# A recurrence laid out by feature instead of by token, in a fused two-layer model

**Profile.** One profiled execution on the slowest core, in us unless ns is written; L12 is line 12 of the kernel. 1 busy time (PEld: TensorE's weight loads), 2 busy tenths in 40 slices (PEclk: granted clock), 3 DMA queues, 4 the chain that ended last, 5 costly groups with the idle time before them and its releaser, 6 DMA issues. The chain is left out here.

```text
span 1145.1 us, 40001 instructions
## 1 busy us (share of the span) xinstructions
PE 988.0 (86%) x12354; PEld 730.8 (64%) x12354; DVE 969.3 (85%) x3522; ACT 751.9 (66%) x1971; POOL 534.7 (47%) x979
## 2 busy tenths in 40 slices
PE   3688888788858999999999999987777789999997
PEld 1355554444537888888878788876666546666664
DVE  1888999999977888888888888859999968888884
ACT  0577777778756676676767677654444457777774
POOL 1777888888842222232222222215555534454451
PEclk9899999999977999999999999989999979999999
DMA  5700000000000000000000000000000000000000
GB/s 196 243 6 6 1 1 0 0 0 0 1 1 2 3 3 1 1 1 1 1 1 0 1 1 3 3 1 1 1 0 0 1 2 19 14 16 14 13 18 18
DMA packets 6758, 17.00 MB, mean 15 GB/s; under 512 B 2630, under 2 KB 5606, under 8 KB 5862
## 3 DMA queue, kind: packets, MB, share of 16 engines
q1 hardware_dynamic: 6080, 15.69, 4.1%
q10 hardware_dynamic: 576, 0.13, 0.1%
HBM read 12.25 MB, written 3.05 MB: 13 GB/s over the span
## 5 line engine op out<-in xcount | busy, mean ns | idle before, releaser
L1321 DVE TENSOR_TENSOR e_weighed<-e_hidden,bank 128x372 f32<-128x372 f32 x512 | 271.5, 532 | 38.7 <-ACT e_hidden L1270 24.5
L1270 ACT ACTIVATE e_hidden<-bank,consts 128x372 f32<-128x372 f32 x512 | 256.6, 572 | 69.9 <-PE bank L1180 68.3
L1205 PE MATMUL bank<-e_weighed,consts 128*64 128x186 f32 x2048 | 185.2, 321 | 1.3 <-DVE e_weighed L1321 1.2
L1180 PE MATMUL bank<-e_xt,w_hi 128*64 128x372 f16 x1024 | 166.4, 324 | 0.0
L313 POOL TENSOR_TENSOR norm_parts<-normed,norm_parts 93x256 f16<-93x256 f32 x128 | 87.0, 680 | 169.6 <-DVE norm_parts L295 167.7
L1180 PE MATMUL bank<-e_xt,w_lo 128*64 128x372 f16 x1024 | 166.2, 323 | 0.0
L1205 PEld LDWEIGHTS bank<-e_weighed,consts 128*64 128x64 f32 x2048 | 152.0, 137 | 12.2 <-DVE e_weighed L1321 3.6
L262 POOL TENSOR_TENSOR rstd<-var_eps,neghalf 93x4 f32<-93x4 f32 x128 | 129.0, 1008 | 10.0
L258 POOL TENSOR_TENSOR var_eps<-variances,eps 93x4 f32<-93x4 f32 x128 | 28.2, 220 | 209.7 <-DVE variances L246 201.7
L220 DVE BATCH_NORM_STATS2 stats<-residual 93x6 f32 (+1 forms) x512 | 84.0, 209 | 19.8 <-DMA residual<-tokens 19.5
L832 POOL TENSOR_TENSOR a_kmask<-a_k,consts 128x752 f32<-128x752 f32 x64 | 91.3, 1447 | 19.7 <-ACT a_k L733 19.3
(11 more groups left out here) (219 smaller groups left out, 2589.3 us busy)
## 6 DMA issues: line engine op xcount, KB each, us to landing
pixels<-in_x SPq DMA_DIRECT2D x4, 1536.0 KB, 8.7
out<-residual SPq DMA_DIRECT2D x32, 93.0 KB
residual<-in_txt SPq DMA_DIRECT2D x2, 1232.0 KB
consts<-in_f SPq DMA_DIRECT2D x1, 2446.5 KB, 23.5
consts<-in_f SPq DMA_DIRECT2D x1, 500.5 KB, 3.9
residual<-tokens SPq DMA_DIRECT2D x12, 32.0 KB, 2.2
consts<-in_f SPq DMA_DIRECT2D x1, 376.0 KB, 14.9
residual<-tokens ACTq DMA_DIRECT2D x4, 32.0 KB, 3.0
```

The lines of the kernel that those rows point to most:

```text
L1180: last = nc.tensor.matmul(bank[HB + c % 4][s * D:(s + 1) * D, 0:N], w[:, c * 128 + s * D:c * 128 + (s + 1) * D], xt[:, r, 0:N], start=m == ...
L1205: last = nc.tensor.matmul(bank[YB][s * D:(s + 1) * D, 0:N // 2], w2[:, c, :], wh[:, c % RING, s * (N // 2):(s + 1) * (N // 2)], start=c == ...
L1270: nc.scalar.activation(hid[:, c % RING, :], bank[HB + c % 4][:, 0:N], ACT.Gelu, bias=b1[:, c:c + 1], scale=1.0 / WS0).then_inc(s_g, 1)
L1321: nc.vector.tensor_tensor(wh[:, c % RING, :], hid[:, c % RING, :], bank[WB + c // 2 % 2][:, 0:N], ALU.mult).then_inc(s_z, 1)
```

**Starting point.**

- time, median of 3: 1142.87 us
- profiled execution: time, span: 1146.91 us, 1145.1 us
- granted TensorE clock, mean: 0.971 of full speed
- busy in the span: PE / DVE / ACT / POOL: 988.0 / 969.3 / 751.9 / 534.7 us
- reciprocal of the recurrence (L1532), DVE, x32: 56.0 us

**Task.**

```python
xx = jnp.pad(x, ((0, 0), (1, 0), (0, 0)))[:, :-1]
xk = x * time_mix_k + xx * (1.0 - time_mix_k)
xv = x * time_mix_v + xx * (1.0 - time_mix_v)
xr = x * time_mix_r + xx * (1.0 - time_mix_r)
k = jnp.exp(jnp.clip(xk @ Wk, -60.0, 30.0))
v = xv @ Wv
r = xr @ Wr
sum_k = jnp.cumsum(k, axis=1)
kv = k * v
...
wkv = jnp.einsum('tu,buc->btc', W, kv)
rwkv = jax.nn.sigmoid(r) * wkv / sum_k
return rwkv @ Wo
```

**Patch.** The sums take the keys (and the products of key and value) of two samples as the stationary operand and the 93 x 93 time matrix as the moving one, so that they come out with two samples' features on 128 partitions and 2 x 93 tokens along the free axis. The receptances are projected apart from keys and values, by feature, with the weights stationary. Denominators, reciprocals and quotients then work on 128 x 186 instead of 93 x 256 elements, and the quotients are the stationary operand of the output matmul as they are: the two turning matmuls and the copy behind them are gone. TensorE's order becomes sums, output, projections, turning x; VectorE's becomes statistics, denominator, aggregation and centring, reciprocal, clip, quotient, addition, scaling. Exponentials and the copy of the values are done for four samples at once.

```diff
         xt = k.sb("t_xt", [128, 2, GB, TE], F16)
         raw = k.sb("t_exp_raw", [T, 2, GB, D])
         ek = k.sb("t_exp_k", [T, 2, GB, D])
-        er = k.sb("t_exp_r", [T, 2, GB, D])
         v = k.sb("t_v", [T, 2, GB, D])
         kv = k.sb("t_kv", [T, 2, GB, D])
-        den = k.sb("t_den", [T, GB, D])
-        inv = k.sb("t_inv", [T, GB, D])
-        rw = k.sb("t_rw", [T, 2, GB, D])
-        rt = k.sb("t_rwt", [128, 2, 2 * T])
-        KVR, SUM, XB, RT, OUT = 0, 2, 4, 5, 6
+        er = k.sb("t_exp_r", [128, 2, 2 * T])
+        den = k.sb("t_den", [128, 2 * T])
+        inv = k.sb("t_inv", [128, 2 * T])
+        rw = k.sb("t_rw", [128, 2, 2 * T])
+        KV, R, SUM, XB, OUT = 0, 2, 4, 6, 7
         bank = k.bank
-        (s_set, s_xt, s_kvr, s_raw, s_clip, s_er, s_v, s_kv, s_sum, s_den, s_inv, s_rw, s_rtr, s_rt, s_out) = (
-            k.sem("t_" + x) for x in ("zeroed", "x_columns", "kvr", "exps_raw", "exps_clipped", "exp_r", "v_copied", "kv", "sums",
-                                      "denominators", "inverses", "rw", "rw_turned", "rw_copied", "outputs"))
+        (s_set, s_xt, s_kvm, s_rm, s_raw, s_clip, s_er, s_v, s_kv, s_sum, s_den, s_inv, s_rw, s_out) = (
+            k.sem("t_" + x) for x in ("zeroed", "x_columns", "keys_values", "receptances", "exps_raw", "exps_clipped", "exp_r",
+                                      "v_copied", "kv", "sums", "denominators", "inverses", "rw", "outputs"))
         block = ctx.enter_context(nc.Block())
-
-        def kvr(q, which):
-
-            return bank[KVR + q][0:T, 0:6 * D].rearrange("p (b n e) -> p b n e", b=2, n=3)[:, :, which, :]
+        terms = [(1, k.hi["kvra"]), (1, k.lo["kvra"]), (0, k.hi["kvrb"]), (0, k.lo["kvrb"])]
+
+        def keys_values(p, which):
+
+            return bank[KV + p][0:T, :].rearrange("p (b n e) -> p b n e", b=GB, n=2)[:, :, which, :]
         @block.tensor
         def _(pe):
                 pe.wait_ge(s_kv, g + 1)
                 wait(pe, s_rw, g - 1)
-                nc.tensor.matmul(bank[SUM + p][0:T, 0:GB * D], k.time[:, :], kv[:, p, :, :].rearrange("p b e -> p (b e)"),
-                                 start=True, stop=True)
-                nc.tensor.matmul(bank[SUM + p][0:T, GB * D:2 * GB * D], k.c("tri")[0:T, :],
-                                 ek[:, p, :, :].rearrange("p b e -> p (b e)"), start=True, stop=True).then_inc(s_sum, 1)
+                for m, (x, w) in enumerate(((kv, k.time[:, :]), (ek, k.c("tri")[0:T, :]))):
+                    for s in range(2):
+                        last = nc.tensor.matmul(bank[SUM + p][:, (2 * m + s) * T:(2 * m + s + 1) * T],
+                                                x[:, p, 2 * s:2 * s + 2, :].rearrange("p b e -> p (b e)"), w,
+                                                start=True, stop=True)
+                last.then_inc(s_sum, 1)
             def multiply(g, p):
                 if not exists(g):
                     return
                 pe.wait_ge(s_xt, g + 1)
+
+                wait(pe, s_raw, g - 1)
+                wait(pe, s_v, g - 1)
                 for b in range(GB):
-                    if b % 2 == 0:
-
-                        wait(pe, s_raw, 2 * g - 2 + b // 2 + 1)
-                        wait(pe, s_er, 2 * g - 2 + b // 2 + 1)
-                        wait(pe, s_v, 2 * g - 2 + b // 2 + 1)
-                    terms = [(1, k.hi["kvra"]), (1, k.lo["kvra"]), (0, k.hi["kvrb"]), (0, k.lo["kvrb"])]
                     for m, (at, w) in enumerate(terms):
-                        last = nc.tensor.matmul(bank[KVR + b // 2][0:T, b % 2 * 3 * D:(b % 2 + 1) * 3 * D],
-                                                xt[:, p, b, at:at + T], w[:, :], start=m == 0, stop=m == 3)
-                    if b % 2 == 1:
-                        last.then_inc(s_kvr, 1)
-
-            def turn_quotients(g, p):
+                        last = nc.tensor.matmul(bank[KV + p][0:T, b * 128:(b + 1) * 128], xt[:, p, b, at:at + T],
+                                                w[:, 0:2 * D], start=m == 0, stop=m == 3)
+                last.then_inc(s_kvm, 1)
+
+                wait(pe, s_er, g - 1)
+                batches = xt[:, p, :, :].rearrange("p (s h) t -> p h s t", h=2)
+                for m, (at, w) in enumerate(terms):
+                    for h in range(2):
+                        last = nc.tensor.matmul(bank[R + p][h * D:(h + 1) * D, 0:2 * T], w[:, 2 * D:3 * D],
+                                                batches[:, h, :, at:at + T], start=m == 0, stop=m == 3)
+                last.then_inc(s_rm, 1)
+
+            def output(g, p):
                 if not exists(g):
                     return
                 pe.wait_ge(s_rw, g + 1)
-
-                wait(pe, s_rt, g)
-                for s in range(2):
-                    last = nc.tensor.transpose(bank[RT][:, s * T:(s + 1) * T],
-                                               rw[:, p, 2 * s:2 * s + 2, :].rearrange("p b e -> p (b e)"),
-                                               k.c("ident")[0:T, 0:T])
-                last.then_inc(s_rtr, 1)
-
-            def output(g, p):
-                if not exists(g):
-                    return
-                pe.wait_ge(s_rt, g + 1)
                 wait(pe, n.added, g)
                 for s in range(2):
-                    last = nc.tensor.matmul(bank[OUT][0:T, s * 128:(s + 1) * 128], rt[:, p, s * T:(s + 1) * T],
+                    last = nc.tensor.matmul(bank[OUT][0:T, s * 128:(s + 1) * 128], rw[:, p, s * T:(s + 1) * T],
                                             k.c("wo"), start=True, stop=True)
                 last.then_inc(s_out, 1)
             def steps(i, p):
                 q = 1 - p
+                sums(i + 1, q)
+                output(i, p)
                 multiply(i + 2, p)
-                sums(i + 1, q)
-                turn_quotients(i, p)
-                output(i, p)
                 if exists(i + 3):
                     wait(pe, s_xt, i + 3)
         def _(act):
             def steps(i, p):
                 q = 1 - p
-                if exists(i):
-                    act.wait_ge(s_rtr, i + 1)
-
-                    wait(act, s_out, i - 1)
-                    nc.scalar.activation(rt[:, p, :], bank[RT][:, 0:2 * T], ACT.Copy).then_inc(s_rt, 1)
                 g = i + 2
                 if exists(g):
+                    act.wait_ge(s_kvm, g + 1)
+
+                    wait(act, s_clip, g - 1)
+                    nc.scalar.activation(raw[:, p, :, :], keys_values(p, 0), ACT.Exp, scale=1.0 / WS1).then_inc(s_raw, 1)
+
+                    wait(act, s_kv, g - 1)
+                    nc.scalar.activation(v[:, p, :, :], keys_values(p, 1), ACT.Copy, scale=1.0 / WS1).then_inc(s_v, 1)
+                    act.wait_ge(s_rm, g + 1)
                     wait(act, s_den, g - 1)
-                    wait(act, s_kv, g - 1)
-
-                    wait(act, s_clip, g - 1)
-                    for b in range(2):
-                        act.wait_ge(s_kvr, 2 * g + b + 1)
-                        nc.scalar.activation(raw[:, p, 2 * b:2 * b + 2, :], kvr(b, 0), ACT.Exp, scale=1.0 / WS1).then_inc(s_raw, 1)
-                        nc.scalar.activation(er[:, p, 2 * b:2 * b + 2, :], kvr(b, 2), ACT.Exp, scale=-1.0 / WS1).then_inc(s_er, 1)
-                        nc.scalar.activation(v[:, p, 2 * b:2 * b + 2, :], kvr(b, 1), ACT.Copy, scale=1.0 / WS1).then_inc(s_v, 1)
+                    nc.scalar.activation(er[:, p, :], bank[R + p][:, 0:2 * T], ACT.Exp, scale=-1.0 / WS1).then_inc(s_er, 1)
                 if exists(i + 3):
                     act.wait_ge(n.tr, i + 4)
-                    wait(act, s_kvr, 2 * (i + 2))
+                    wait(act, s_rm, i + 2)
                     nc.scalar.activation(xt[:, q, :, 1:TE], k.turned(XB), ACT.Copy).then_inc(s_xt, 1)
                 n.high_by_scalar(act, i + 4, p)
                 if exists(i + 2):
                     g = i + 2
                     pool.wait_ge(s_clip, g + 1)
-                    pool.wait_ge(s_v, 2 * g + 2)
+                    pool.wait_ge(s_v, g + 1)
                     wait(pool, s_sum, g - 1)
                     nc.gpsimd.tensor_tensor(kv[:, p, :, :], ek[:, p, :, :], v[:, p, :, :], ALU.mult).then_inc(s_kv, 1)
         @block.vector
         def _(dve):
+            def denominators(g, p):
+                if not exists(g):
+                    return
+                dve.wait_ge(s_sum, g + 1)
+                dve.wait_ge(s_er, g + 1)
+
+                wait(dve, s_inv, g)
+                nc.vector.scalar_tensor_tensor(den[:, :], er[:, p, :], 1.0, bank[SUM + p][:, 2 * T:4 * T], ALU.add,
+                                               ALU.mult).then_inc(s_den, 1)
+
+            def inverses(g, p):
+                if not exists(g):
+                    return
+                dve.wait_ge(s_den, g + 1)
+
+                wait(dve, s_rw, g)
+                nc.vector.reciprocal(inv[:, :], den[:, :]).then_inc(s_inv, 1)
+
+            def quotients(g, p):
+                if not exists(g):
```

(47 more changed lines are left out.)

**After the run.** The kernel now needs 0.62% more time.

The changed kernel takes 1150.13 us (median of 4 runs, 1149.56 to 1150.38) against 1142.80 us before: ratio 1.0062, 95% interval 1.0044 to 1.0079. It is slower by about 7 us. The two profiled executions lie closer together (1150.38 and 1146.91 us), because the one of before ran 4 us above its timed runs; the ratio rests on the timed runs.

The account below looks back on a forecast made before the run. VectorE's list per group was taken to set the recurrence's pace. Of 0.58 us saved per group, idling left 0.13 us times 31, 4 us, plus 1 us of drain: 1137.5 us, range 1129 to 1145.

Parts of the forecast that it names:

- VectorE's denominator, reciprocal and quotient get 0.58 us shorter per group: Recurrence, VectorE: 186 instead of 256 elements save about 71 ns each on denominator and quotient, about 440 on the reciprocal.
- Most of it is lost because VectorE reaches the denominator too early in its list: Recurrence: denominator right after the statistics, so VectorE idles about 0.45 us per group and a group takes about 4.5 us.
- the chain from clip over GpSimd's product and the sums to the denominator: Recurrence, clip start to denominator: about 2.1 us instead of 2.33, as the new sums stream fewer columns.
- VectorE's work in the meantime: Recurrence: clip, quotient, addition, scaling and statistics fill only about 1.7 us before the denominator.
- The gain of 0.13 us a group: Recurrence: a group falls from 4.65 to about 4.5 us; 0.13 us times 31 groups gives 4 us.
- TensorE's clock stays as it was: Recurrence: busy times were read at full TensorE clock; the forecast gave no term for a changed clock.
- the predicted gain of 5.3 us: Whole kernel: 4 us from 31 groups plus about 1 us once from a shorter drain, to 1137.5 us.
- The way to slower that was named, projections that come late: TensorE's row before the exponential, 24 projections instead of 16: 0.25 us late means 4.75 us groups, 1146 us; slower 0.19.

**Why the prediction was wrong.**

The prediction was 1137.5 us, slightly faster; measured were 1150.1 us against 1142.8, 0.6% slower. The main cause is TensorE's clock: in the recurrence it is granted in full before the change from 783 us on, and 0.83 to 0.91 of it in stretches of 20 us after it. With six matmuls on constants added to each step, in TensorE's wait, the clock was 1.00 in every step and the kernel took 1139.5 us, 10.6 us less for more work. A step is the time from one group of four samples to the next; 31 of them lie between the first reciprocal of the recurrence and the last.

- **VectorE's denominator, reciprocal and quotient get 0.58 us shorter per group: right.** The reciprocal was put at 1749 - 440 = 1309 ns and measured 1305; the quotient at 338 ns and measured 335; the denominator fell from 418 to 349 ns. VectorE's busy time per step fell less, from 4.50 or 4.54 us to 4.03 us in the shortest full-clock steps; the scaling, which now runs beside GpSimd's product, grew from 408 to 608 ns on average.
- **Most of it is lost because VectorE reaches the denominator too early in its list: right, with luck in the sizes.** Predicted were 0.45 us idle ahead of the denominator and a step of about 4.5 us; full-clock steps take 4.49 to 4.66 us, and one of 4.49 shows 0.42 us idle. With VectorE's list alone put back in the old order, they took 4.17 to 4.34 us. But the chain from clip over GpSimd's product and the sums to the denominator was put at 2.1 us, because the sums stream fewer columns, and took 2.25: from the start of the sums to the denominator it is 1.17 us, against 1.14 before. VectorE's work in the meantime was put at 1.7 us and took 1.83. The two errors cancel in the idle time. The gain of 0.13 us a group was too large even at full clock: it was counted from 4.65 us, an average that includes a step of 5.97 us partly at the lower clock. Four steady steps before take 4.60 us on average, and 4.57 with the new order and six added matmuls.
- **TensorE's clock stays as it was: this step failed.** The sum took every duration at full clock, because the trace before showed 1.00, and it was not asked what the new order would do to TensorE. Before, TensorE worked 3.36 to 3.44 us of a step of 4.5 to 4.75 us and waited in two pieces, for the turned quotients (at most 0.5 us) and for x (at most 0.8 us). After, the shortest full-clock step has 3.18 us of work and one wait of 1.31 us for GpSimd's product, and the clock goes to and fro between its two levels. A step wholly at 1.2 GHz takes 5.65 us instead of 4.49. Over 31 groups that is 151.0 us, against 140.6 with six added matmuls and the clock at 1.00 throughout: 10.4 us, about twice the predicted gain of 5.3 us.
- **The way to slower that was named, projections that come late, was seen only where the clock was lowered.** In the full-clock steps the exponential is there before the reciprocal ends, and the clip does not wait for it. From 780 to 915 us the clip waited 10 times, 5.4 us in all, each time in a step that ran at the lower level in part (mean clock 0.76 to 0.95). With six added matmuls and the clock at 1.00 it did not wait once from 780 to 900 us.
- **The layout is not to blame.** With both lists in the old order, and the same layout and matmuls, the kernel took 1129.6 us, 1.2% less than before the change, at a clock of 1.00 and 4.15 us a group. Of the 0.58 us, 0.47 arrived there on average over 31 groups (4.65 to 4.18 us), and about 0.42 between steady steps, averaged over four.

On what released the clock: the added matmuls did nothing but occupy TensorE in its wait. The Trainium skill says of this gate in "TensorE: Matmul & The Clock Gate", Part 1, that "the default state is throttled, and activity releases the throttle". The traces agree with that: in the changed order, 1.00 with six added matmuls per step, mostly 1.00 with two, 0.83 to 0.91 with none. The same page of the Trainium skill describes, under "HAM oscillation — how this bites in real kernels", waits for DMA between bursts of matmuls that send the clock down again and again. Here the levels alternate too, but TensorE waits for GpSimd's product, from 780 to 915 us at most 1.5 us at a time.

What stays open is which property of the new order tips the clock. TensorE's work and its wait changed together: two added matmuls made the work of a step 0.22 us longer and the wait at full clock shorter (1.09 to 1.27 us instead of 1.31 or 1.39), and steps alike in both kept 1.00 for 69 us before the clock fell. Work per step does not decide it alone: with VectorE's list put back, TensorE had as much to do in a step as in the changed kernel (3.10 to 3.26 us), waited 1.0 to 1.1 us, and kept 1.00 from 820 to 900 us, after 0.74 from 800 to 820 us. VectorE's order thus has a part in it, and it does not keep the clock up by itself. TensorE's order put back alone was not tried.

**What to carry to other kernels.**

Before summing durations, ask whether TensorE will still be granted the clock at which they were measured, and look at the granted clock of the stretch before anything else in the trace after. Change a layout and the order of the engines' lists one at a time: here the layout was worth 1.2%, and the new order turned it into a loss of 0.6%. When matmuls sit in a loop with waits, test the clock with a few matmuls on constants in the wait; if the kernel gets faster by doing more, the clock is part of what it loses, and the order of the lists is worth a trial.

**What the runs showed of the hardware.**

From 780 to 900 us of the changed kernel the clock fell again and again although TensorE never waited more than 1.5 us for the product and was busy for 14.9 to 16.1 us of every 20, and two matmuls more per step, 0.2 us of work, which also shortened the wait by 0.2 us, brought most of it back. It did not fall in the wait: once it fell at 863.4 us, amid the projections (a matmul went from 0.22 to 0.31 us), 1.6 us after a wait of 1.39 us had ended.

VectorE's scaling (two inputs in SBUF) and GpSimd's product of keys and values slow each other when they overlap, and it is the later one that pays. Busy time and mean in ns, first in the changed kernel (772 to 920 us), then with both lists in the old order (785 to 895 us):

```profile
L1483 POOL TENSOR_TENSOR t_kv<-t_exp_k,t_v 93x256 f32<-93x256 f32 x31 | 22.4, 722 | 9.9 <-DVE t_exp_k L1525 8.8
...
L283 DVE TENSOR_TENSOR normed<-centred,rstd 93x256 f32<-93x256 f32 x31 | 18.9, 608 | 0.0
```

```profile
L1483 POOL TENSOR_TENSOR t_kv<-t_exp_k,t_v 93x256 f32<-93x256 f32 x26 | 25.2, 968 | 2.0
...
L283 DVE TENSOR_TENSOR normed<-centred,rstd 93x256 f32<-93x256 f32 x26 | 11.0, 422 | 1.9
```

Where the product starts first, scaling takes 608 ns and the product 722; where scaling starts first, 422 and 968. The Trainium skill gives the rule in "SBUF — State Buffer", "SBUF: two separate sides": such an operation of VectorE and one of GpSimd share a pair of ports, and the one that starts first holds it. The trace agrees as to who pays.
